# Cross attention and a gated feed-forward on eight cores: two of the three weight loads moved behind the second query stacks, and down's largest weight found by VectorE

### Which function is being tuned?

```
x = x + xattn(layernorm(x), ctx)
    Q = x Wq, K = ctx Wk, V = ctx Wv, split in 16 heads
    softmax(Q K^T / 4) V, heads joined, times Wo, plus bo
x = x + ffn(layernorm(x))
    h = silu(x wg^T) * (x wu^T)     256 -> 768
    h wd^T                          768 -> 256
```

### What does the change do?

POOL issues gate's load as before, then waits for q_stacked[1] (48 = 3 transfers of 16) and issues up's and down's. sum_squares treats gate and up alone (two squares, one addition, two halvings: SQ_STEPS is 5). VectorE gets largest_down between divide(0, 1) and residual_and_stats(0): a wait for down's weights and one reduction of their 1536 columns to the largest absolute value, into a second column of largest. flag_weights compares that column with 2048 in an instruction of its own, and the two flags go through TensorE and back as two columns.

```diff
--- before.py
+++ after.py
@@ -45,7 +45,7 @@
 W_SCALE = 1.0 / 127.0
 INT_EXACT = 2048.0
 SQ_COLS = DK * FF // 4
-SQ_STEPS = 3 + 2 + 2
+SQ_STEPS = 2 + 1 + 2
 WARM_UPS = 17
 TWO_ONES = float.fromhex("0x1.0078000000000p-7")
 SILUS = 4
@@ -106,8 +106,8 @@
         shapes = ([P, DK, FF], [P, DK, FF], [P, FT, D])
         w16 = [sb(f"w16_{n}", s, F16) for n, s in enumerate(shapes)]
         w_sq = sb("w_sq", [P, 3, DK * FF], F32)
-        largest = sb("largest", [P, 1], F32)
-        too_large = sb("too_large", [P, 1], F16)
+        largest = sb("largest", [P, 2], F32)
+        too_large = sb("too_large", [P, 2], F16)
         w_large = sb("w_large", [1, 1], I32)
 
         w32 = [w_sq[:, n, :].rearrange("p (k n) -> p k n", n=shapes[n][2]) for n in range(3)]
@@ -270,10 +270,12 @@
                     tile = x1[:, NT * b + t, :]
                     nc.gpsimd.tensor_tensor(tile, tile, bo_bc[:], ALU.add).then_inc(bo_added, 1)
 
-            def load_weights(places, loaded, count):
+            def load_weights(places, loaded, count, ahead=None):
 
                 for n in range(3):
                     src = (wg, wu, wd)[n].rearrange("(k p) n -> p k n", p=P)
+                    if ahead is not None and n == 1:
+                        pool.wait_ge(ahead, 16 * 3)
                     pool.dma_start(places[n], src).then_inc(loaded[n], count)
 
             def sum_squares():
@@ -286,7 +288,7 @@
                     done += 1
                     pool.wait_ge(squares_done, done)
 
-                for n in range(3):
+                for n in range(2):
                     flat = w16[n][:].rearrange("p k n -> p (k n)")
                     pool.wait_ge(w16_loaded[n], 16)
                     into(w_sq[:, n, :], flat, flat, ALU.mult)
@@ -308,7 +310,7 @@
             for padded in neg_max:
                 nc.gpsimd.memset(padded[:], 0.0).then_inc(pads_ready, 1)
             pool.wait_ge(q_stacked[0], 16 * 3)
-            load_weights([w[:] for w in w16], w16_loaded, 16)
+            load_weights([w[:] for w in w16], w16_loaded, 16, q_stacked[1])
             pool.wait_ge(bo_loaded, 16)
             add_bo(0)
             add_bo(1)
@@ -417,12 +419,19 @@
                 dve.wait_ge(pv_ready, n + 1)
                 nc.vector.tensor_copy(o_t[0][:, n, :], bank(PV_BANK[n])[:, 0:N]).then_inc(pv_copied, 1)
 
+            def largest_down():
+
+                dve.wait_ge(w16_loaded[2], 16)
+                nc.vector.tensor_reduce(largest[:, 1:2], w16[2][:].rearrange("p k n -> p (k n)"), AXX, ALU.max,
+                                        apply_absolute_value=True).then_inc(largest_found, 1)
+
             def flag_weights():
 
                 dve.wait_ge(squares_done, SQ_STEPS)
-                nc.vector.tensor_reduce(largest[:], w_sq[:, 0, 0:SQ_COLS], AXX, ALU.max).then_inc(largest_found, 1)
-                dve.wait_ge(largest_found, 1)
-                nc.vector.tensor_scalar(too_large[:], largest[:], INT_EXACT ** 2, None, ALU.is_ge).then_inc(flags_made, 1)
+                nc.vector.tensor_reduce(largest[:, 0:1], w_sq[:, 0, 0:SQ_COLS], AXX, ALU.max).then_inc(largest_found, 1)
+                dve.wait_ge(largest_found, 2)
+                nc.vector.tensor_scalar(too_large[:, 0:1], largest[:, 0:1], INT_EXACT ** 2, None, ALU.is_ge)
+                nc.vector.tensor_scalar(too_large[:, 1:2], largest[:, 1:2], INT_EXACT, None, ALU.is_ge).then_inc(flags_made, 1)
 
             def divide(b, t):
 
@@ -452,7 +461,7 @@
 
             def count_flags():
                 dve.wait_ge(flags_counted, 1)
-                nc.vector.tensor_reduce(w_large[:], banks[0:1, FLAG_BANK, 0:1], AXX, ALU.max).then_inc(flag_set, 1)
+                nc.vector.tensor_reduce(w_large[:], banks[0:1, FLAG_BANK, 0:2], AXX, ALU.max).then_inc(flag_set, 1)
 
             def hidden(b, f):
                 i = FT * b + f
@@ -497,6 +506,7 @@
                 if s == STEPS - 2:
                     divide(0, 0)
             divide(0, 1)
+            largest_down()
             residual_and_stats(0)
             flag_weights()
             for t in range(NT):
@@ -836,7 +846,7 @@
 
                 pe.wait_ge(flags_made, 1)
                 pe.wait_ge(pair_exp, STEPS - 1)
-                nc.tensor.matmul(banks[0:1, FLAG_BANK, 0:1], ones16[:], too_large[:], start=True,
+                nc.tensor.matmul(banks[0:1, FLAG_BANK, 0:2], ones16[:], too_large[:], start=True,
                                  stop=True).then_inc(flags_counted, 1)
 
             def gate_up(b, f, split):
```

### Where does the old version spend its time?

How to read it: one execution, slowest core, us unless ns; L and a number is a source line. 1 busy time by engine, 2 the same in 40 slices (tenths; PEclk the granted TensorE clock), 3 DMA queues, 4 the chain that set the end, 5 groups by cost and what they waited for, 6 DMA issues and landing times.

```text
span 82.0 us, 1558 instructions; the slowest of 8 cores (77.6 to 82.0 us)
## 1 busy us (share of the span) xinstructions
PE 68.7 (84%) x587; PEld 46.4 (57%) x587; DVE 48.7 (59%) x111; ACT 40.9 (50%) x77; POOL 34.9 (43%) x41
## 2 busy tenths in 40 slices
PE   1999999969997933998879799979999889999700
PEld 1999688534562403334435456436888577988200
DVE  4415478366969931929497823763729772594710
ACT  0800443232239840858778993486681364365200
POOL 5923009007981929999999500030030846000000
PEclk9999999999999999659999999999999999999997
DMA  0789443335399994000000000000000000030021
GB/s 0 233 231 295 141 155 91 101 96 192 20 106 136 224 229 60 0 8 0 0 4 0 0 12 0 0 0 0 0 8 0 0 0 0 0 128 8 0 70 65
DMA packets 5672, 5.36 MB, mean 65 GB/s; under 512 B 544, under 2 KB 4768, under 8 KB 5664
## 3 DMA queue, kind: packets, MB, share of 16 engines
q1 hardware_dynamic: 4000, 3.48, 14.0%
q0 software_dynamic: 1328, 1.18, 11.1%
q10 hardware_dynamic: 336, 0.59, 2.5%
HBM read 4.33 MB, written 0.52 MB: 59 GB/s over the span
## 4 chain that ended last, share of the span: by engine, by line
PE 55%; DVE 21%; DMA 6%; issue 6%; POOL 3%; ACT 3%; DVEq 1%; POOLq 0%; ACTq 0%
DVE neg_max L411 11%; PE banks L859 10%; PE banks L795 8%; PE banks L723 7%; DMA x<-in_x 6%; PE banks L873 5%; PE banks L681 5%; PE banks L831 5%; PE banks L703 3%; PE banks L692 3%; POOL rstd L264 3%; DVE xn L371 2%; DVE stats L346 2%; PE banks L808 2%; PE banks L823 1%
## 5 line engine op out<-in xcount | busy, mean ns | idle before, releaser
L411 DVE TENSOR_REDUCE neg_max<-banks 128x2 f16<-128x512 f32 x32 | 20.5, 691 | 9.2 <-PE banks L723 9.2
L575 ACT ACTIVATE probs<-banks 128x1024 f32<-128x1024 f32 x16 | 16.3, 1024 | 7.8 <-PE banks L759 7.4
L723 PE MATMUL banks<-k_stack,q_stack 64*128 64x256 f16 x64 | 11.4, 285 | 4.5 <-issue 2.5
L723 PEld LDWEIGHTS banks<-k_stack,q_stack 64*128 64x128 f16 x64 | 3.9, 96 | 12.1 <-DVE neg_max L411 6.6
L759 PE MATMUL banks<-q_aug,k_stack 64*128 64x256 f16 x64 | 10.6, 286 | 0.0
L264 POOL TENSOR_TENSOR rstd<-var_eps,power 128x2 f32<-128x2 f32 x4 | 2.8, 701 | 16.5 <-DVE var_eps L354 16.5
L285 POOL TENSOR_TENSOR w_sq<-w 128x1536 f32<-128x1536 f16 x3 | 8.2, 2746 | 3.8 <-DMA w<-in_wg 2.1
L285 POOL TENSOR_TENSOR w_sq<-w_sq 128x1536 f32<-128x1536 f32 (+2 forms) x4 | 9.7, 2420 | 0.3
L795 PE MATMUL banks<-probs,v_pad 128*32 128x256 f32 x128 | 9.4, 416 | 0.0
L859 PE MATMUL banks<-xt_h,w 128*128 128x256 f16 x48 | 9.2, 273 | 0.0
L859 PE MATMUL banks<-xt_l,w 128*128 128x256 f16 x48 | 9.2, 273 | 0.0
(11 more groups left out here) (73 smaller groups left out, 109.6 us busy)
## 6 DMA issues: line engine op xcount, KB each, us to landing
x<-in_x SPq DMA_DIRECT2D x2, 256.0 KB, 6.3
out<-x SPq DMA_DIRECT2D x4, 128.0 KB, 2.2
ctx_f<-in_ctx_t ACTq DMA_DIRECT2D x2, 192.0 KB, 6.3
w<-in_wg POOLq DMA_DIRECT2D x1, 384.0 KB, 7.3
w<-in_wu POOLq DMA_DIRECT2D x1, 384.0 KB, 10.6
w<-in_wd POOLq DMA_DIRECT2D x1, 384.0 KB, 12.5
wq_f<-in_wq SPq DMA_DIRECT2D x1, 256.0 KB, 6.0
wo_f<-in_wo SPq DMA_DIRECT2D x1, 256.0 KB, 8.4
```

The source lines that it names most:

```text
L411: nc.vector.tensor_reduce(neg_max[s % NEG_MAXES][:, :, HALF * e], bank(MAX_BANK[e]).rearrange("q (h k) -> q h k", h=NT), AXX, ALU.max, neg ...
L575: nc.scalar.activation(probs[b][:, p].rearrange("k e j q -> k e (j q)"), banks[:, first:first + 2, :], ACT.Exp).then_inc(pair_exp, 1)
L723: last = nc.tensor.matmul(bank(MAX_BANK[e])[:, N * h:N * (h + 1)], q_stack[b][half(e), column(b, p), P * h:P * (h + 1)], k_stack[b][half(e ...
```

### What were the times without the change?

| what | us |
|---|---|
| median of 3 runs (82.92, 83.52, 84.78) | 83.52 |
| the profiled execution's own time | 83.89 |
| its span, slowest core (core 0) | 82.0 |
| TensorE matmuls busy, core 0 | 68.7 (84%) |
| VectorE busy | 48.7 (59%) |
| ScalarE busy | 40.9 (50%) |
| POOL busy | 34.9 (43%) |

### What happened to the run time?

Change in run time: -3.5%.

The changed kernel takes 80.46 us (median of 10 runs, 80.19 to 80.67); the kernel before took 83.83 (10 runs, 82.83 to 84.78). The ratio is 0.9645, with a 95% interval of 0.9607 to 0.9683: 3.6% faster. The forecast was 80.2 us, within 79.2 to 82.0. The profiled launch took 80.78 us for a span of 78.6. In some launches of every kernel here one die's cores run at a lower clock and need some per cent more; medians are of all launches, ratios of those without this.

A forecast was written before the change was run, and what follows sets the result against it. Slow cores were bound by query stacks landing late among weight loads, then a low clock: 2.53 + 1.45 = 4.0 us on core 0. Slowest core 78.3 plus 1.89 around the span gave 80.2 us, range 79.2 to 82.0.

The forecast's parts named there:

- The gap: Before step 8 on core 0: TensorE's 2.53 us wait goes, as the query stacks land near 27 us.
- One of the signs: In the changed profile, q_stack's last landing was to come under 5.5 us.
- The tail: From step 8 to the end: 48.5 to 48.6 us at the full clock, with or without a wait before.
- The slowest core: Core 5 was to end last, at 78.3 us, against 82.0 for core 0 before.
- The low clock: After step 8 on core 0: TensorE's lower clock level costs 1.45 us and was counted as gone.
- part 2: VectorE finds down's largest value, sparing POOL 6.2 us; worth nothing by itself, pays for POOL's later start.
- rival A: Part of the wait before step 8 stays beside gate's load: 80.7 to 81.7 us; chance 17%.
- Rival C: At VectorE's comparison the flag comes late through up's load and the squares, so slower: 85.5 us; chance 3%.
- The moved loads and the squares: POOL's issues for up and down move to 25.2 to 28.4 us; squares end at 44.9, cover 4.4 us.
- part 1: up's and down's loads issued behind q_stacked[1]; removes 2.53 us of wait and 1.45 of clock on core 0.
- Down's reduction: On VectorE before the first residual: 1.85 us, hidden in 2.71 us of idle time, cost 0.
- The rival that blamed the issue: SP's own late issue delays the stacks before step 8, so no change: 83 to 84 us; chance 8%.

The follow-up runs named there:

- part 2 alone: Changed kernel with all three weight loads issued where they were, keeping only VectorE's reduction over down's weights: 84.09 us, ratio 1.0055 to the kernel before.
- the pause by bo: Changed kernel with TensorE also waiting at step 8 for bo's additions on POOL: 83.80 us, ratio 0.9943 to the kernel before.
- Without part 2: Kernel before with only up's and down's loads put behind q_stacked[1], POOL squaring all three weights: 81.12 us, ratio 0.9684.
- the flags: Changed kernel with down's reduction moved behind residual_and_stats(0), so TensorE stands before the flags' matmul: 82.90 us, ratio 0.9916 to the kernel before.

### Why was the prediction right?

**The gap.** It named the crowd of weight packets as the cause of the late stacks. Both halves of the change alone and the three positions of the wait bear this out: with three loads ahead a gap over 0.3 us is there on seven or eight of the eight cores, with two on six, with one or none on no core. The stacks' landing "near 27", between 25.2 and 28.4, was measured, by POOL's release, at 25.7 to 28.0 over the eight cores. One of the signs missed: the last landing was to take under 5.5 us and took 5.5 on core 6 and 6.0 on core 2. It cost nothing, as POOL's release on core 2 came at 27.28 and step 8 at 28.77.

**The tail.** 48.5 to 48.6 us from step 8 to the end was read from cores 3 and 5. In the changed kernel it is 78.6 - 30.04 = 48.6 on core 6, and 48.1 to 48.7 over all eight. The two cores gave a narrower figure than the kernel has: in the kernel before, core 6 kept the full clock from 28 to 74 us and took 49.0.

**The slowest core.** 78.3 against 78.6. Core 6 starts its P V matmuls at 29.03, later than any core did before; the head of the kernel varies by more than the one profile showed. The prediction also expected the cores within about 1 us: they are within 1.4. What lies around the span was 2.2 us in the profiled launch, not 1.89. Each is 0.3 us, so the profiled launch, 80.78, lies 0.6 above the forecast of 80.2, and the median of 80.46 lies 0.3 above it.

**The low clock.** That it goes was right; the reason was too narrow. "Core 5 kept the high one after a longer pause" is true and is no rule: core 6 of part 2 alone fell after 1.33 us (its granted clock was 0.55 from 32 to 34 us), and core 2 kept the clock after 2.59 in the pause by bo. The forecast held since no pause was left, not by this reason. The price of 1.45 us, read on core 0 alone, is also the top of what the cores show at step 8; the mean is about 1. Had rival A come true, its price of 80.7 to 81.7 could have lacked a microsecond of clock on some cores.

**Rival C.** Its sum has a slip: 5 us more than the forecast of 80.2 are 85.2, not 85.5. No run tested a late flag by itself.

**The moved loads and the squares.** On core 6 up's landed at 28.02 + 6.3 = 34.3 and down's at 28.74 + 7.6 = 36.3, against 35.7 and 39.1 taken for a release at 28.4; the squares were done at 44.4, against 44.9. The cover was 5.7 us there, not 4.4, as VectorE also asked later than the 49.3 taken. Without part 2 it was gone on half of the cores. The prediction said that part 2 is worth nothing by itself and pays for the later start; alone it gave nothing, with part 1 0.5 us.

**Down's reduction.** 1.74 us against 1.85, idle time left 1.04 against about 0.9. The term that was mis-sized is the cover: not the 2.71 us before the first residual alone, but 2.71 + 0.50, since the second residual starts only when its own projection is done. So "a late load would be paid in full" was wrong by half a microsecond. The forecast did not hang on it.

**The rule of the Trainium skill.** "DMA: Bandwidth & Descriptors", section Queues, rings and completion order, states that a semaphore's increment lands only behind every earlier write of that DMA engine across its queues, and also that an engine takes turns between queues by packets. That the third load adds only 0.7 us to the median landing, where the second adds 3.1, fits turns taken until the stacks' packets are through. On core 6 gate landed at 19.49 + 7.0 = 26.5 and the stack at 27.8, an order that either rule allows; the runs don't tell the two apart.

### What carries over to other kernels?

When the cores of one program differ by several per cent, compare them stage by stage before changing anything: the fast core shows the time without the stall, and the difference is its price. Look at what is queued beside a small transfer on the path: here the same 128 KB took 2.0 us alone and 8.8 beside three bulk loads. Hold back what isn't needed soon, but leave a load where it is if the small transfer still lands in time. When work is moved behind a wait, sum what its engine has to do until its next deadline; here it ran out by half a microsecond, and either less work or another order around the same wait gave it back.

### What did the runs show that was not expected?

A pause of TensorE costs more than its length on some cores. After pauses of 1.50 us (the flags) four of eight cores dropped to the lower level and four didn't, in one launch. By the times from step 8 to the end (48.1 to 49.0 us at the full clock, 49.0 to 50.0 on cores that fell, over the kernel before, part 2 alone and the pause by bo) a fall costs about 1 us there, by the means; before the flags it cost about 1.5. What decides is open.

SP's own issue of a stack slows down in the crowd. Before the change two issues took 1.23 to 2.62 us by core; this is SP's row of core 0:

```profile
...
20.39 2.62 SPq L201 DMA_DIRECT2D q_stack<-q_h  x2
...
```

In the changed kernel, and with all loads behind the stacks, the same two took 1.16 to 1.18 on every core (in three of the other runs one core needed 1.28 to 1.68). So some of the stacks' lateness, up to 1.4 us, was in the issue. Why the issue slows is open. The rival that blamed the issue was half right about the place, and wrong that moving the loads would not help.
